# ScalarE's weight passes one per gap, and the zero rows written early, in a graph and expert kernel

## The diff under test

1. In the 16 tiles of splitting, scaling and rounding no longer follow each other: scaling stands behind evictions 1 and 8, rounding behind 4 and 11. Squares stand behind evictions 9 and 13 and no longer as a pair ahead of the tile.
2. SyncE fills all of `xs_d` with zeros in 42 transfers of 1.31 MB inside layer 1, one behind each adjacency store, and all of `meta_d` with one. The stores of zeros behind each expert's last row, and the computation of where they go, are gone. GpSimd waits for the fills before its first scatter.
3. The total and the table are made inside the branch, right behind the last tile.
4. Two of the five late expert weights are loaded by ScalarE at the last tile of layer 2, the other three by ScalarE when the first rows are in; GpSimd only waits for them. The bias `eb2b` is loaded before layer 2.

```diff
-HIGH_AT = (2, 10)
+SCALE_AT, HIGH_AT = (1, 8), (4, 11)
+SQUARE_AT = (9, 13)
...
-        zrow = part(work, 6144, 4 * D).rearrange("p (h c) -> p h c", h=2)
+        zrow = part(work, 4096, 4 * D).rearrange("p (h c) -> p h c", h=2)
+        mfill = part(work, 0, 4 * FT, I32, META_P).rearrange("p (k f c) -> p k f c", k=2, c=2)
...
+                def fill(n):
+                    sp.dma_start(xs_d[bass.ds(n * FILL * P, FILL * P), :].rearrange("(p r) c -> p r c", r=FILL),
+                                 zrow[:, 0:1, :].to_broadcast([P, FILL, 2 * D])).then_inc(s_fill, 16)
...
+                sp.wait_ge(s_zeros, 1)
                 with sp.Fori(1, NE) as i:
                     store_adj(2 * i, 0)
+                    fill(2 * (i - 1))
                     sp.wait_ge(s_wraw_used, 4 * i - 2)
                     load_pair(i - 1, 1)
                     store_adj(2 * i + 1, 1)
+                    fill(2 * (i - 1) + 1)
...
                 with sp.Fori(NE + 1, NT // 2 - 1) as i:
                     store_adj(2 * i, 0)
+                    fill(2 * (i - 2))
                     store_adj(2 * i + 1, 1)
+                    fill(2 * (i - 2) + 1)
...
-            sp.wait_ge(s_pads, 1)
-            for i in range(NE):
-                r = sp.value_load(padi[0:1, i:i + 1], min_val=0, max_val=NE * CAPR - FT)
-                sp.dma_start(xs_d[bass.ds(r, FT), :].rearrange("(h p) c -> p h c", p=P), zrow).then_inc(s_pads_out, 16)
             for i in range(2):
                 sp.wait_ge(s_scat[i], 64 * even(NT)[i])
-            sp.wait_ge(s_none, 16 * 3)
-            sp.wait_ge(s_pads_out, 16 * NE)
             sp.wait_ge(s_tab, 1)
             load_rows(0, 0)
             load_rows(1, 1)
-            sp.wait_ge(s_padm_out, 16 * NE)
...
+            pool.wait_ge(s_none, 16 * 2)
+            pool.wait_ge(s_fill, 16 * FILLS)
             with pool.If(bad < 1):
...
-            def load_late(e):
-                pool.dma_start(wts[:, e, :], split_d[e]).then_inc(s_late[(e - EARLY) % 2], 16)
-            pool.wait_ge(s_t[1], NT)
-            pool.wait_ge(s_acc[1], NT)
-            load_late(EARLY)
             scatter(NT - 1, 0)
-
             pool.wait_ge(s_exp, EARLY)
-            for i in range(2):
-                pool.wait_ge(s_rows[i], 16)
-                pool.wait_ge(s_meta[i], 16)
             for e in range(EARLY, NE):
-                if e < NE - 1:
-                    load_late(e + 1)
-                pool.wait_ge(s_late[(e - EARLY) % 2], 16 * ((e - EARLY) // 2 + 1))
+                pool.wait_ge(s_late[e - EARLY], 16)
                 pool.nop().then_inc(s_exp, 1)
...
                     if post and j == T_AT:
                         t_copy(t - 1, 0)
+                    if expert is not None and j in SCALE_AT:
+                        scale_w(expert, 2 * half + SCALE_AT.index(j))
                     if expert is not None and j in HIGH_AT:
                         high_w(expert, 2 * half + HIGH_AT.index(j), first and not half)
+                    if squares is not None and j in SQUARE_AT:
+                        square_one(squares, half, SQUARE_AT.index(j))
+
+            def scale_w(e, w):
+
+                act.wait_ge(s_win_w[w % 2], 32 * e + 16 * (w // 2) + 16)
+                scale = scl[:, S_E1:S_E1 + 1] if w < 2 else scl[:, S_E2:S_E2 + 1]
+                act.activation(w_in[w % 2], w_in[w % 2], ACT.Copy, scale=scale).then_inc(s_scaled, 1)
 
             def high_w(e, w, first=False):
 
-                act.wait_ge(s_win_w[w % 2], 32 * e + 16 * (w // 2) + 16)
                 if not first:
                     act.wait_ge(s_whl_out[w % 2], 32 * e + 16 * (w // 2))
-                scale = scl[:, S_E1:S_E1 + 1] if w < 2 else scl[:, S_E2:S_E2 + 1]
-                act.activation(w_in[w % 2], w_in[w % 2], ACT.Copy, scale=scale).then_inc(s_scaled, 1)
                 act.wait_ge(s_scaled, 4 * e + w + 1)
                 act.activation(w_hl[w % 2][:, 0:1024], w_in[w % 2], ACT.Copy).then_inc(s_high, 1)
...
+                if last:
+                    act.wait_ge(s_acc[1], NT)
+                    for e in range(EARLY, EARLY + 2):
+                        act.dma_start(wts[:, e, :], split_d[e]).then_inc(s_late[e - EARLY], 16)
...
-            act.wait_ge(s_pads, 1)
-            for i in range(NE):
-                r = act.value_load(padi[0:1, i:i + 1], min_val=0, max_val=NE * CAPR - FT)
-                act.dma_start(meta_d[bass.ds(r, FT), :].rearrange("(h p) c -> p h c", p=P), metap[:, :, :]
-                              ).then_inc(s_padm_out, 16)
+            for i in range(2):
+                act.wait_ge(s_rows[i], 16)
+            for e in range(EARLY + 2, NE):
+                act.dma_start(wts[:, e, :], split_d[e]).then_inc(s_late[e - EARLY], 16)
...
+            def total():
+                pe.wait_ge(s_pos, NT)
+                pe.matmul(cnp, ones[:, :], msum[:, :], start=True, stop=True).then_inc(s_cntp, 1)
```

More of the change, by code:

```diff
@@ L65 @@
 assert NF % 2 == 0
+FILLS, FILL = 42, 10
+assert FILLS * FILL * P >= NE * CAPR + FT
+META_P = 104
+META_ROWS = META_P * 2 * FT
+assert META_ROWS >= NE * CAPR + FT
 QT = 7
@@ L111, in build @@
     table_d = dram("table_d", (NPAD, 2 * D), F16)
-    xs_d = dram("xs_d", (NE * CAPR + FT, 2 * D), F16)
-    meta_d = dram("meta_d", (NE * CAPR + FT, 2), I32)
+    xs_d = dram("xs_d", (FILLS * FILL * P, 2 * D), F16)
+    meta_d = dram("meta_d", (META_ROWS, 2), I32)
     with ExitStack() as ctx:
@@ L267, in build @@
         meta = [sb(f"meta{i}", [P, 2, 2], I32) for i in range(2)]
-        metap = sb("metap", [P, 2, 2], I32)
         ml = [sb(f"ml{i}", [P, 2, 2], I32) for i in range(2)]
@@ L273, in build @@
         cend = sb("cend", [P, NE], F32)
-        padf = sb("padf", [P, NE], F32)
-        padi = sb("padi", [1, NE], I32)
         fi_i = sb("fi_i", [1, NF], I32)
@@ L357, in build @@
         s_cntp = sem("s_cntp")
-        s_pads = sem("s_pads")
-        s_pads_out = sem("s_pads_out")
-        s_padm_out = sem("s_padm_out")
+        s_zeros = sem("s_zeros")
+        s_fill = sem("s_fill")
         s_tab = sem("s_tab")
@@ L364, in build @@
         s_early = sem("s_early")
-        s_late = [sem(f"s_late{i}") for i in range(2)]
+        s_late = [sem(f"s_late{i}") for i in range(NE - EARLY)]
         s_exp = sem("s_exp")
@@ L506, in _ @@
                 store_adj(2 * NE + 1, 1)
+                assert 2 * (NE - 1) + 2 * (NT // 2 - 2 - NE) == FILLS
                 with sp.Fori(NE + 1, NT // 2 - 1) as i:
                     store_adj(2 * i, 0)
+                    fill(2 * (i - 2))
                     store_adj(2 * i + 1, 1)
+                    fill(2 * (i - 2) + 1)
                 store_adj(NT - 3, 0)
@@ L518, in _ @@
                 load_pair(NE - 1, 1)
+                sp.wait_ge(s_zeros, 1)
+                with sp.Fori(0, FILLS) as n:
+                    sp.dma_start(xs_d[bass.ds(n * FILL * P, FILL * P), :].rearrange("(p r) c -> p r c", r=FILL),
+                                 zrow[:, 0:1, :].to_broadcast([P, FILL, 2 * D])).then_inc(s_fill, 16)
                 general(0)
             sp.wait_ge(s_zrow, 1)
-            sp.dma_start(xs_d[NE * CAPR:NE * CAPR + FT, :].rearrange("(h p) c -> p h c", p=P), zrow).then_inc(s_none, 16)
-            sp.dma_start(meta_d[NE * CAPR:NE * CAPR + FT, :].rearrange("(h p) c -> p h c", p=P), metap[:, :, :]
+            sp.dma_start(meta_d.rearrange("(p r) c -> p (r c)", p=META_P), mfill.rearrange("p k f c -> p (k f c)")
                          ).then_inc(s_none, 16)
@@ L531, in _ @@
                 sp.wait_ge(s_whl_out[i], 16 * NW // 2)
+            sp.dma_start(eb2b, eb2.rearrange("e c -> (e c)").rearrange("(a n) -> a n", a=1).to_broadcast(
+                [P, NE * D])).then_inc(s_eb2, 16)
             with sp.If(bad < 1):
@@ L558, in _ @@
                 general(1)
[L561 to L566, removed]
             def load_rows(f, slot):
@@ L576, in load_meta @@
                              ).then_inc(s_meta[slot], 16)
-            sp.wait_ge(s_pads, 1)
-            for i in range(NE):
-                r = sp.value_load(padi[0:1, i:i + 1], min_val=0, max_val=NE * CAPR - FT)
-                sp.dma_start(xs_d[bass.ds(r, FT), :].rearrange("(h p) c -> p h c", p=P), zrow).then_inc(s_pads_out, 16)
+            sp.wait_ge(s_t[1], NT)
+            sp.wait_ge(s_acc[1], NT)
+            sp.wait_ge(s_early, 16 * EARLY)
+            sp.nop().then_inc(s_exp, EARLY)
             for i in range(2):
                 sp.wait_ge(s_scat[i], 64 * even(NT)[i])
-            sp.wait_ge(s_none, 16 * 3)
-            sp.wait_ge(s_pads_out, 16 * NE)
             sp.wait_ge(s_tab, 1)
@@ L616, in _ @@
             pool.iota(ids_i[:, :], pattern=[[P, NT]], base=0, channel_multiplier=1)
-            ch.link(pool.memset(metap[:, :, :], 0))
-            pool.iota(metap[:, :, 0], pattern=[[P, 2]], base=NPAD, channel_multiplier=1)
             pool.iota(fi_i[:, :], pattern=[[1, NF]], base=0, channel_multiplier=0)
@@ L655, in _ @@
             low_x(NX - 1)
```

(71 more changed lines are left out.)

## The program it belongs to

```python
def sage(x, src, dst, W_l, b_l, W_r):
    summed = segment_sum(x[src], dst); deg = segment_sum(1, dst)
    return summed / max(deg, 1) @ W_l + b_l + x @ W_r
x = x + sage(relu(sage(layernorm(x), W1...)), W2...)
xf = layernorm(x)
top_w, top_i = top_k(xf @ Wg + bg, 2); top_w = softmax(top_w)
for e in range(8):
    h = gelu(xf @ W1[e] + b1[e])                 # 256 -> 1024
    out += w_dense[:, e:e + 1] * (h @ W2[e] + b2[e])   # 1024 -> 256
x = x + out
```

## Where the time went without the edit

| what | us |
|---|---|
| median of 3 runs (lowest, highest) | 2286.28 (2284.91, 2287.56) |
| the profiled execution, its own time | 2286.91 |
| its span | 2285.4 |
| TensorE busy | 2060.1 (90%) |
| VectorE busy | 1508.7 (66%) |
| ScalarE busy | 1120.6 (49%) |
| GpSimd busy | 554.3 (24%) |

### Its profile

How to read it: one execution, slowest core, us unless ns; L and a number is a source line. 1 busy time by engine, 2 the same in 40 slices (tenths; PEclk the granted TensorE clock), 3 DMA queues, 4 the chain that set the end, 5 groups by cost and what they waited for, 6 DMA issues and landing times.

```text
span 2285.4 us, 64270 instructions
## 1 busy us (share of the span) xinstructions
PE 2060.1 (90%) x21169; PEld 1805.5 (79%) x21170; DVE 1508.7 (66%) x4194; ACT 1120.6 (49%) x2040; POOL 554.3 (24%) x480
## 2 busy tenths in 40 slices
PE   0189999989999999999999999999299999999996
PEld 0078888877777888888888888888289999999995
DVE  4787676678888777344444444444377777787775
ACT  6756666567767555233333333333144444444442
POOL 4600000034433000023222322233122232222322
PEclk9999999999999999999999999999699999999998
DMA  8324444246665222274545544553653333333332
GB/s 187 115 104 153 172 153 172 103 176 219 215 209 191 122 102 104 77 244 158 156 149 164 165 155 150 156 171 129 136 168 46 51 46 49 48 47 49 48 48 33
DMA packets 128893, 293.81 MB, mean 129 GB/s; under 512 B 41184, under 2 KB 100704, under 8 KB 115536
## 3 DMA queue, kind: packets, MB, share of 16 engines
q1 hardware_dynamic: 83808, 209.08, 28.0%
q0 software_dynamic: 35808, 77.74, 14.3%
q10 hardware_dynamic: 9232, 6.44, 0.9%
HBM read 164.28 MB, written 128.94 MB: 128 GB/s over the span
## 4 chain that ended last, share of the span: by engine, by line
PE 77%; DVE 7%; ACT 5%; issue 5%; DMA 3%; SPq 1%; ACTq 0%; DVEq 0%; POOL 0%; POOLq 0%
PE bank L1026 19%; PE bank L1028 18%; PE bank L1239 12%; PE bank L1255 12%; PE bank L1016 6%; PE bank L1055 6%; ACT work L895 2%; DVE onehots L1439 2%; PE bank L1041 1%; PE bank L1037 1%; DMA arena<-split_d 1%; PE bank L1226 1%; ACT arena L875 1%; ACT arena L819 1%; DVE sel L1607 1%
## 5 line engine op out<-in xcount | busy, mean ns | idle before, releaser
L1028 PE MATMUL bank<-arena 128*128 128x256 f16 x4802 | 1105.4, 273 | 0.0
L1026 PE MATMUL bank<-arena 128*128 128x257 f16 (+1 forms) x4802 | 1105.2, 273 | 0.0
L875 ACT ACTIVATE arena<-bank 128x392 f16<-128x392 f32 x784 | 378.2, 497 | 268.3 <-PE bank L1016 255.6
L1026 PEld LDWEIGHTS bank<-arena 128*128 128x128 f16 x4802 | 468.8, 98 | 46.5
L1028 PEld LDWEIGHTS bank<-arena 128*128 128x128 f16 x4802 | 468.1, 97 | 44.6
L984 ACT ACTIVATE work<-bank,eb1T,cc 128x256 f32<-128x256 f32 x448 | 252.8, 565 | 330.7 <-PE bank L1239 330.7
L1239 PE MATMUL bank<-work,arena 128*128 128x256 f16 x2688 | 368.0, 274 | 1.1 <-DVE work L1710 1.1
L1255 PE MATMUL bank<-arena,work 128*128 x2688 | 366.2, 273 | 0.0
L1016 PE MATMUL bank<-onehots 128*128 128x98 f16 x3136 | 272.2, 209 | 52.6 <-ACT arena L875 35.5
L1016 PEld LDWEIGHTS bank<-onehots 128*128 128x128 f16 x3136 | 211.6, 99 | 106.4 <-DVE onehots L1439 48.6
L1255 PEld LDWEIGHTS bank<-arena,work 128*128 128x128 f16 x2688 | 262.9, 98 | 30.6
(11 more groups left out here) (201 smaller groups left out, 1919.6 us busy)
## 6 DMA issues: line engine op xcount, KB each, us to landing
adj_d<-arena SPq DMA_DIRECT2D x47, 1568.0 KB, 5.4
arena<-adj_d SPq DMA_DIRECT2D x47, 1568.0 KB, 6.4
arena<-in_L_ffn_W SPq DMA_DIRECT2D x32, 512.0 KB, 6.0
work<-in_L_ffn_W POOLq DMA_DIRECT2D x32, 512.0 KB, 5.9
split_d<-work POOLq DMA_DIRECT2D x32, 512.0 KB, 4.8
work<-xs_d SPq DMA_DIRECT2D x56, 256.0 KB, 2.7
arena<-split_d POOLq DMA_DIRECT2D x5, 2048.0 KB, 10.7
arena<-in_x SPq DMA_DIRECT2D x7, 896.0 KB, 6.9
```

The lines of the kernel that those rows point to most:

```text
L875: act.activation(view.rearrange("p a (s n) -> p a s n", n=GRP), cps[j % 2][:, 0:SUB * KW].rearrange("p (s a n) -> p a s n", s=SUB, n=GRP), ...
L1026: pe.matmul(into[:, 0:width], block, table[:, a, 0:width], start=(a == 0), stop=False, skip_group_check=True)
L1028: last = pe.matmul(into[:, 0:D], block, table[:, a, LO[layer]:LO[layer] + D], start=False, stop=(a == NT - 1), skip_group_check=True)
```

## On the chip

New time over old: 0.986, so faster.

The changed kernel takes 2253.46 us (median of 4 runs, 2253.21 to 2254.91) against 2285.6 us: a ratio of 0.986, 95% interval 0.9843 to 0.9877, about 32 us less. Its profiled span is 2251.7 us, 33.7 us shorter than before. The prediction said 2256 us.

A forecast was written before the change was run, and what follows sets the result against it. The prediction took layer 1 to be bound by TensorE, held up by ScalarE's late evictions, and summed 2286 - 31 (evictions) - 18 (behind layer 2) + 19 (fills) = 2256 us, range 2232 to 2288.

The forecast's parts named there:

- ScalarE's waits: Layer 1: with one pass in each gap, the reserve count bank covers nearly all TensorE waits for evictions, about 31 us off.
- The price in layer 1: Splitting stretch: fills bring DMA to about full load, adjacency stores fall behind, evictions wait; 1.2 us on each of 16 tiles, about 19 us.
- The passage: Behind layer 2: the first expert tile starts at about 1632.5 us instead of about 1651, about 18 us off.
- a start at 1619.5, some 7 and some 5: Behind layer 2: total follows at about 1619.5 us, table takes some 7 us more, rows some 5, before the first expert tile.

## Afterwards

### Why the prediction was right in its sum, and in which step it was wrong

**What shortened the kernel.** Spreading ScalarE's passes over the gaps between evictions is worth 18.5 us: with the passes alone put back, the changed kernel takes 2271.98 us instead of 2253.46. The rest of the gain, 15.2 us of the profiled span, lies behind layer 2, 12.7 of them in the passage to the first expert tile, where eight stores of zeros and 4.79 us of leaving the branches are off the chain. This second part is read from the chains of the two traces; no run put those pieces back one at a time. The predicted 2256 us missed the measured 2253.46 us by 2.5 us.

**ScalarE's waits.** The prediction held that TensorE waited for late evictions because two passes in one gap outlast the two count banks, and that about 31 us of such waits would go. They went: from 30.9 us in 43 waits to 5.4 us in one. The one left comes, by the trace, from the first weight chunk of the splitting. GpSimd's sequencer has reached the first subtraction at 456.3 us, and it starts at 463.7. So the next chunk for that buffer is loaded late, and ScalarE, which now wants it 13 evictions after rounding the first and no longer 16, waits 7.1 us for it. The same pause of 7.6 us stood before the change, when nothing waited behind it. With only 17 fills, all issued before 400 us, this wait of TensorE was still 4.7 us.

**The price in layer 1: the step that failed.** The prediction took 19 us back because the fills would fill up the DMA engines, make adjacency stores late and so hold evictions. The DMA engines did go from 0.60 to 0.84 busy in the splitting stretch, but neither ScalarE nor TensorE has a wait for a store. With 17 fills instead of 42, and none in the splitting stretch or behind it, the share fell to 0.62 and the time by 1.5 us. The size was taken from the stretch of zero stores behind layer 2, mixed with transfers of 8 bytes a row and 0.86 busy for 2.12 MB, which gave up to 10 us for a fill. In place a fill of 1.31 MB took about 4.2 us of the engines, also among other traffic; why its rows cost less than half as much is not shown.

What was really taken back came from elsewhere. Once ScalarE no longer holds TensorE, VectorE's one-hots do: TensorE's waits for them rose from 6.5 to 18.8 us. The waits named by the trace, 25.5 us fewer for ScalarE and 12.3 us more for VectorE, leave 13.2 of the 18.4 us by which layer 1 became shorter; the rest has no name there. The one-hots are late because GpSimd subtracts the low halves at the same time: some of them take up to 2,403 ns where the others take 682. With three quarters of the subtraction left out, the changed kernel took 2235.99 us, 17.5 us less, and TensorE was busy for all 210 us of the splitting stretch. With the same cut the kernel before lost only 3.6 us, and it still waited 24.8 us for evictions there. So the collision was in the kernel all along, hidden behind ScalarE, and the change brought it to the front. With the cut in both kernels the change is worth 46.2 us and without it 32.1, so the collision takes back about 14 us of what the change brings. The 19 us of the prediction are near these 14 us by accident: the sum came out close with a wrong cause in it.

The Trainium skill has the rule for such a collision ("SBUF — State Buffer", section "Who interferes with whom"): a VectorE instruction with two SBUF inputs contends with a GpSimd instruction that reads SBUF, over a pair of ports that the two share as an exclusive lock. The trace agrees: one-hots compare two SBUF tensors, and one that started 0.31 us into a subtraction took 2.40 us while the subtraction took its usual 2.16; where a subtraction took 3.90 us, the one-hots beside it kept their 0.56 and 0.68 us.

**The passage.** The prediction put the first expert tile 18.5 us nearer to the end of layer 2, with the table as the last thing waited for. The tile came 12.7 us nearer. The table took 7.4 us, some 7 as forecast. The last scatter of 8-byte rows took longer: it landed 7.16 us after its issue, where 3.8 us is the median in layer 2, behind two weight loads of 2.1 MB that the change had put ahead of it. With these two loads moved behind the rows, the scatter left the chain and the rows landed 4.3 us earlier. But ScalarE then issued five loads ahead of its first copy, and the time was 2252.62 us, within the spread of the changed kernel's runs. A smaller miss lies at the end: from the landing of the rows to the first matmul 2.3 us passed, 1.3 of them three issues of weight loads by ScalarE ahead of its first copy. The prediction's terms (a start at 1619.5, some 7 and some 5) add up to 1631.5 us and leave 1 us for that in the 1632.5 that it names. So the 18 us of this term measured 12.7 us up to the first expert tile, and 15.2 us with what came behind it.

### What to carry to other kernels

When a wait is taken away, look for the engine that will be late next: one whose operations are already stretched in that stretch, even if no matmul waits for it yet there, as the one-hots at 1,020 ns instead of 558 did here before the change. Check the price of a transfer on transfers of its own shape: the stores of 256 rows behind layer 2 gave more than twice what a fill of 1,280 rows cost for each row. A busy share of 0.84 on the DMA engines, as in this splitting stretch, is no wait in itself.

### What the runs showed of the hardware that was not expected

- Rows of 1 KB written as one fill of 10 rows per partition cost about 50 ns of an engine for each packet: 23.8% of 16 x 210 us over the 15,931 packets that q1 gained, one adjacency store more among them. In the stretch of zero stores before the change it was 110 ns (74.7% of 16 x 20 us over 2,176 packets). What makes the difference is not shown.
- GpSimd's first subtraction starts 7.4 us after its sequencer has reached it (7.6 us before the change); the later ones show no such pause.
